# Two-stage graph attention on eight cores: the stage change in a new order on all engines

## The chip, the cores and the metric

The kernel runs on the 8 cores of one Trainium2 chip. Each core has a matrix engine (PE, with its weight loads PEld), a vector engine (DVE), a scalar engine (ACT), a general engine (POOL) and a queue processor (SP) that issues DMAs. The metric is the time of one execution in microseconds (us), that of the slowest core. Engines run their own instruction streams in order, and meet by semaphores.

## The reference

128 graphs of 128 nodes with 384 features, in float32; each core takes 16 graphs. A first block of two graph-attention layers and a second block of one are each applied to a normalised input and added to x:

```python
h = relu(layernorm(x));  x = x + L0(h, adj)     # first block, two layers
h = relu(layernorm(x));  x = x + L1(h, adj)     # second block

# L0, for each of its two layers l
u = (h @ (h W_left).T * triu(adj) + h @ (h W_right).T * triu(adj, 1).T) / sqrt(384)
e = exp(u) * adj
ctx = (e / (sum(e) + 1e-10)) @ (h W_lin + b_lin)
h = relu((ctx - mean) / (std + 1e-3) * ln_a + ln_b)

# L1
p = softmax(h @ h.T / sqrt(384)) * adj;  attn = p / (sum(p) + 1e-10)
ctx = upper(attn) @ (h W_left + b_left) + diag(attn) * (h W_self + b_self)
      + lower(attn) @ (h W_right + b_right)
out = relu(layernorm(ctx) * gamma + beta)
```

## The kernel before

**Stages.** `l0_phase` is stage one, `l1_phase` stage two; each is one block with a program for every engine, and all engines meet between the blocks. The 16 graphs of a core go through in four groups of G = 4 graphs. Tiles have 128 partitions (nodes or features). Float32 products are made of three reduced-precision ones: every operand is split into `hi` (a cast on ACT) and `lo` (original less `hi`, on DVE or POOL), and PE adds hi·hi, hi·lo and lo·hi.

**Stage one.** A and B are the two layers. The list `order` is written out by hand and gives PE's steps: `turn` (12 transposes of the normalised input into `ht`), `project` (`pt`, six pieces through three banks `pp`), `values` (graph by graph), `scores` (in two halves of two graphs) and `context` (one product per graph, reading `eu_hi`, `eu_lo`, `val_hi`, `val_lo`). Layer A of group t and layer B of group t - 1 alternate; t = LAST = 3 is the last round, and B's group LAST comes after the loop. Behind it, `turn(A, groups)` turns stage two's first group, which is read back from the scratch tensor `x2` into `xin` and centred by `centre(2, LAST + 1, ...)`. Every engine's calls around this are likewise written out: `turned`, `last_exponential` and `last_e_high` on ACT; `turned_low`, `last_scores`, `last_mask_exp`, `last_e_low`, `values_out` and `last_values_low` on DVE; `masks`, `sigma_inverse` and `values_low` on POOL. Stage two's three weight matrices are loaded, cast and split here as weights 6, 7 and 8 (`weights_high`, `weights_low`). SP stores `x2` (L305) behind `residual` (L704), waits until it is stored, loads `xres` (L311), and then the adjacencies `adj_tr` and `adj_n` (L243, L244), from which `masks` makes `m_left` and `m_right`.

**Left over from stage one.** Two pieces of its last groups are finished inside stage two's first rounds. `before_*` is group 2: `before_bias` (POOL), the first affine step `before_c * scale + bias` (ACT, L1322), times a1 (`before_times_a`, POOL L1631), plus b1 (`before_plus_b`, POOL L1638), and the residual on DVE (L1488), which waits for `before_step` 5 and lets SP store `x2`'s group 2. `tail_*` is group 3: `tail_divided` (ACT, L1341), its moments on DVE, then inverse, times a1, plus b1.

**Stage two.** In round t PE makes the scores (L1240), the values LEFT, RIGHT and SELF for each of four graphs through four banks, turns the cross scores (L1252), turns the next group (L1277), and makes four contexts. DVE copies values out (L1398), sums the scores, multiplies by the masks (`masked`, L1438 and L1439), takes the next group's moments (`moments(FRONT)`, L1384), makes `et_lo` (L1452), the diagonal (L1444), the next group's `ht_lo` (L1497) and the contexts out (L1407). POOL makes `val_lo` (L1699), the inverse for the next group (`front_inverse`, L1652 and following) and the masks from `adj_tr` (L1706). The last round has an order of its own.

```python
for t in range(groups):             # PE, stage two
    iteration(t)                    # scores, values, turn, contexts
before_bias()                       # POOL, stage two
before_times_a()
pool.wait_ge(consts_set, 1)
masks(0)
before_plus_b()
```

Of the kernel before, what the change touches and what calls it, by code (L numbers as in the profile page):

```python
# [32 lines left out]
P = 128  # L33
# [18 lines left out]
def l0_phase(nc, kept, x, adj, adj_t, w_left, w_right, w_lin_t, b_lin, ln_cols, ln_a1, ln_b1, l1_consts, l1_weights, adj_diag, x2):  # L52
# [10 lines left out]
    with ExitStack() as ctx:  # L63
# [26 lines left out]
        adj_tr = [sb(f"adj_tr{s}", [P, G, S]) for s in (A, B)]  # L90
# [78 lines left out]
        for t in range(1, groups):  # L169
# [9 lines left out]
            else:  # L179
# [4 lines left out]
                  ("values", B, LAST, (0,)), ("turn", A, groups, ()), ("scores", B, LAST, ()),  # L184
# [53 lines left out]
        def _(sp):  # L238
# [76 lines left out]

            sp.wait_ge(l1_consts_loaded, 16 * (len(l1_consts) + 1))
# [120 lines left out]
        def _(act):  # L437
            def turned(s, g):


                for k in range(KC):
                    bank, full, empty, use = bank_of("ht", s, g, k)

                    act.wait_ge(full, use)
                    affine = {} if s == A else {"scale": cols[:, 0, k:k + 1], "bias": cols[:, 1, k:k + 1]}
                    hi = act.activation(ht_hi[set_of(s, g)][:, k, :], bank[:], ACT.Relu, **affine)
                    if s == A:
                        hi.then_inc(ht_hi_ready, 1)
                    else:
                        act.activation(ht[set_of(s, g)][:, k, :], bank[:], ACT.Relu, **affine).then_inc(empty, 1)  # L450
# [127 lines left out]
            for j in ALL:  # L578
                pt_high(B, LAST, (j,))
                if j in (0, 1):  # L580
                    weights_high(6 + j)
                elif j == KC - 1:
                    context_out(B, LAST - 1)
                elif j == KC:
                    context_scale(B, LAST - 1)
            weights_high(8)
            val_high(B, LAST, (0,))
            turned(A, groups)
            last_exponential(0)
            last_e_high(0)  # L590
            val_high(B, LAST, (1,))
            last_exponential(1)
            val_high(B, LAST, (2,))
            last_e_high(1)
# [4 lines left out]
        def _(dve):  # L599
# [188 lines left out]
            for t in range(1, groups):  # L788
# [36 lines left out]
                else:  # L825
# [7 lines left out]
                    centre(2, t + 1, xin, z_ready[A])  # L833
# [4 lines left out]
                    values_out(B, t - 1, (1, 2, 3))  # L838
                    residual(t - 2)
# [3 lines left out]
            for j in ALL:  # L843
                pt_low(B, LAST, (j,))
                if j in (0, 1):
                    weights_low(6 + j)
                elif j == KC - 1:
                    inverse_sums(B, LAST - 1)
            values_out(B, LAST, (0,))
            moments(B, LAST - 1, c[B], c_scaled[B])  # L850
            weights_low(8)
            last_scores(0)
            turned_low(A, groups, (0,))
            last_mask_exp(0)
            turned_low(A, groups, (1,))
            last_e_low(0)
            values_out(B, LAST, (1,))
            last_scores(1)
            values_out(B, LAST, (2,))
            last_mask_exp(1)  # L860
            values_out(B, LAST, (3,))
            last_e_low(1)
# [4 lines left out]
        def _(pool):  # L867
# [118 lines left out]
            masks(B, LAST)  # L986
            sigma_inverse(B, LAST - 1)
            values_low(B, LAST, (0, 1, 2))


def l1_phase(nc, kept, x, x2, adj_t, out):
# [11 lines left out]
    with ExitStack() as ctx:  # L1003
# [25 lines left out]
        adj_tr = sb("adj_tr", [P, G, S])  # L1029
# [32 lines left out]
        x_loaded, xres_loaded, adj_loaded, tail_loaded = sem("x_loaded"), sem("xres_loaded"), sem("adj_loaded"), sem("tail_loaded")  # L1062
# [100 lines left out]
        def _(sp):  # L1163
            def iteration(t):
                if t < groups - 2:
                    if t >= 1:

                        wait_front(sp, t - 1)
                    sp.dma_start(xin[:], x_g[t + 1]).then_inc(x_loaded, 16)
                if t == 0:  # L1170
                    sp.dma_start(adj_tr[:], adj_t_g[0]).then_inc(adj_loaded, 16)
# [128 lines left out]
        def _(act):  # L1300
# [14 lines left out]

            def iteration(t):
                table = jobs(t)
                if t == 0:

                    act.wait_ge(before_step, 2)  # L1320
                    for i in range(G):
                        z = act.activation(before_c[:, i, 0:H], before_c[:, i, 0:H], ACT.Identity,  # L1322
                                           scale=before_inv[:, 3, i:i + 1], bias=before_inv[:, 2, i:i + 1])
                    z.then_inc(before_step, 1)
                for half in range(2):
# [4 lines left out]
                    act.copy(u_cross[:, 2 * half:2 * half + 2, :], cross).then_inc(cross_copied, 1)  # L1330
                for i in range(G):
# [5 lines left out]
                if t == 0:  # L1337

                    act.wait_ge(tail_rsum_step, 2)
                    for i in range(G):  # L1340
                        divided = act.activation(tail_c[:, i, 0:H], tail_c[:, i, 0:H], ACT.Copy, scale=tail_rsum[:, 1, i:i + 1])  # L1341
                    divided.then_inc(tail_divided, 1)
                highs = [job[1:] for job in value_order(t) if job[0] == "val" and job[1] != SELF]
                for n_done, (w, i) in enumerate(highs):
                    if n_done == (1 if t < groups - 1 else 2):

                        act.wait_ge(et_masked, t + 1)
                        act.copy(et_hi[:], et[:]).then_inc(et_hi_ready, 1)
# [271 lines left out]
        def _(pool):  # L1620
# [89 lines left out]
            def iteration(t):  # L1710
# [5 lines left out]
                front_inverse(t)  # L1716
                for i in range(G):
                    value_low(RIGHT, i, t)
# [62 lines left out]
            before_times_a()  # L1781
# [3 lines left out]
            before_plus_b()  # L1785
# [5 lines left out]
def build(nc, x, adj, adj_t, adj_diag, l0_w_left, l0_w_right, l0_w_lin_t, l0_b_lin, l0_ln_cols, l0_ln_a1, l0_ln_b1,  # L1791
# [4 lines left out]
    with ExitStack() as ctx:  # L1796
        def sb(name, shape, dt=F32):
# [9 lines left out]
            **{name: ctx.enter_context(nc.semaphore(name)) for name in ("x2_stored", "out_stored", "last_stored", "final_stored")},  # L1807
            "adj_diag": sb("adj_diag", [P, x.shape[0]]),
            "ident": sb("ident", [P, P]),
# [59 lines left out]
```

## Time and profile before

| | |
|---|---|
| median of 3 runs | 352.05 us (351.77 to 352.09) |
| the profiled execution | 351.98 us |
| its span, first to last instruction, slowest core (core 3) | 350.3 us |
| spans of the 8 cores | 348.9 to 350.3 us |
| mean granted clock of the cores | 0.982 to 0.990 |
| busy time of PE, DVE, ACT, POOL on core 3 | 329.6, 268.9, 168.7, 214.6 us |
| stage one ends, stage two begins | near 227.8 us |

The span is what the profile can explain; the time of an execution has 1.7 us more. Busy time counts an instruction from start to end, and PE's weight loads overlap its products. The clock is the share of full speed that was granted to PE.

### The profile page before, as it was taken

The numbers are of one execution on the slowest core, as the hardware profiler recorded it, in microseconds if no ns is written. First come the engines' busy times: TensorE is split into PE (matmuls) and PEld (weight loads), VectorE is DVE, ScalarE is ACT, GpSimd is POOL, SyncE is SP. The second block draws the span as 40 slices with busy tenths as digits, with TensorE's granted clock in tenths as the row PEclk, the third lists the DMA queues.
The fourth block names the chain that finished last, engine by engine and source line by source line (L and its number), as shares of the span: only waits on it lengthen the run. The fifth ranks groups of instructions, "written<-read, shape, count | busy, mean of one in ns | idle before, by whom it ended". The sixth has DMA issues, their size and how long they took to land. (4 is left out here: it accounts for less than half of the span.)

```text
span 350.3 us, 5271 instructions; the slowest of 8 cores (348.9 to 350.3 us)
## 1 busy us (share of the span) xinstructions
PE 329.6 (94%) x1893; PEld 304.5 (87%) x1893; DVE 268.9 (77%) x572; ACT 168.7 (48%) x329; POOL 214.6 (61%) x252
## 2 busy tenths in 40 slices
PE   7999999999999999999999999799999999998860
PEld 7889889889889889889888889798989999997860
DVE  4778766657557667847778778839999889999997
ACT  1536464545348344447462595574407606716120
POOL 4025462503820993805976525459958998998984
PEclk9999999999999999999999999999999999999995
DMA  7973360100760000176000570041263000250213
GB/s 174 259 196 108 92 209 3 38 22 3 127 138 1 0 2 0 42 191 200 27 1 2 159 196 21 0 122 30 91 183 119 18 14 1 93 180 0 92 67 113
DMA packets 27338, 29.19 MB, mean 83 GB/s; under 512 B 1328, under 2 KB 27056, under 8 KB 27312
## 3 DMA queue, kind: packets, MB, share of 16 engines
q1 hardware_dynamic: 27168, 28.65, 29.2%
q8 instruction: 15, 0.25, 0.3%
q10 hardware_dynamic: 144, 0.20, 0.2%
q14 instruction: 11, 0.09, 0.1%
HBM read 23.34 MB, written 5.51 MB: 82 GB/s over the span
## 5 line engine op out<-in xcount | busy, mean ns | idle before, releaser
L641 DVE TENSOR_TENSOR pt_lo<-pp,pt_hi 128x512 fp32r<-128x512 f32 x48 | 32.6, 685 | 29.4 <-ACT pt_hi L458 29.3
L911 POOL TENSOR_TENSOR val_lo<-val,val_hi 128x384 fp32r<-128x384 f32 x31 | 30.2, 983 | 37.0 <-ACT val_hi L465 36.4
L458 ACT CAST pt_hi<-pp 128x512 fp32r<-128x512 f32 x48 | 28.1, 586 | 50.5 <-PE pp L356 50.5
L1228 PE MATMUL l_pq<-kept_w_hi,ht_split 128*128 128x384 f32 x144 | 49.3, 342 | 1.1 <-DVE l_val L1398 1.1
L1229 PE MATMUL l_pq<-kept_w_lo,ht_split 128*128 128x384 f32 x144 | 48.4, 336 | 0.0
L1230 PE MATMUL l_pq<-kept_w_hi,ht_split 128*128 128x384 f32 x144 | 48.4, 336 | 0.0
L1699 POOL TENSOR_TENSOR l_val_lo<-l_val,l_val_hi 128x384 fp32r<-128x384 f32 x32 | 32.6, 1043 | 2.6 <-ACT l_val_hi L1305 2.6
L465 ACT CAST val_hi<-val 128x384 fp32r<-128x384 f32 x32 | 16.1, 513 | 32.7 <-DVE val L654 32.5
L1228 PEld LDWEIGHTS l_pq<-kept_w_hi,ht_split 128*128 128x128 f32 x144 | 27.1, 188 | 2.4 <-DVE l_val L1398 2.4
L1229 PEld LDWEIGHTS l_pq<-kept_w_lo,ht_split 128*128 128x128 f32 x144 | 27.1, 188 | 0.0
L1230 PEld LDWEIGHTS l_pq<-kept_w_hi,ht_split 128*128 128x128 f32 x144 | 27.1, 188 | 0.0
L884 POOL TENSOR_TENSOR m_right<-adj_n,after 128x512 f32<-128x512 f32 x8 | 10.9, 1362 | 25.4 <-DMA adj_n<-in_adj 25.4
L919 POOL TENSOR_TENSOR eu<-um 128x512 f32<-128x512 f32 x7 | 10.0, 1431 | 24.8 <-DVE um L666 24.8
L654 DVE TENSOR_TENSOR val<-pq,bias 128x384 f32<-128x384 f32 x32 | 16.9, 550 | 6.5 <-PE pq L356 6.5
L354 PE MATMUL pp<-ht_hi_a,kept_w_hi 128*128 128x512 f32 x54 | 21.3, 394 | 0.0
L356 PE MATMUL pp<-ht_hi_a,kept_w_lo 128*128 128x512 f32 x54 | 21.3, 394 | 0.0
L355 PE MATMUL pp<-ht_lo_a,kept_w_hi 128*128 128x512 f32 x54 | 21.3, 394 | 0.0
L355 PE MATMUL pp<-ht_split,w_hi 128*128 128x512 f32 x54 | 21.1, 390 | 0.0
L356 PE MATMUL pp<-ht_split,w_lo 128*128 128x512 f32 x54 | 21.1, 390 | 0.0
L354 PE MATMUL pp<-ht_split,w_hi 128*128 128x512 f32 x54 | 21.0, 389 | 0.0
L1305 ACT CAST l_val_hi<-l_val 128x384 fp32r<-128x384 f32 x32 | 14.8, 509 | 12.9 <-DVE l_val L1398 12.9
L1398 DVE TENSOR_TENSOR l_val<-l_pq,l_bias 128x384 f32<-128x384 f32 x32 | 16.3, 544 | 2.9 <-PE l_pq L1230 2.9
(232 smaller groups left out, 1056.9 us busy)
## 6 DMA issues: line engine op xcount, KB each, us to landing
xres<-in_x SPq DMA_DIRECT2D x4, 768.0 KB, 6.6
xin<-x_scratch SPq DMA_DIRECT2D x4, 768.0 KB, 7.1
xin<-in_x SPq DMA_DIRECT2D x3, 768.0 KB, 10.2
x_scratch<-xres SPq DMA_DIRECT2D x3, 768.0 KB, 3.8
adj_tr<-in_adj_t SPq DMA_DIRECT2D x8, 256.0 KB, 5.7
adj_n<-in_adj SPq DMA_DIRECT2D x8, 256.0 KB, 7.7
l_xres<-x_scratch SPq DMA_DIRECT2D x2, 768.0 KB, 7.9
out<-l_xres SPq DMA_DIRECT2D x2, 768.0 KB, 4.2
```

The costliest lines, as they stand in the source:

```text
L354: pe.matmul(out, l_hi, r_hi, start=(n == 0), stop=False)
L355: pe.matmul(out, l_hi, r_lo, start=False, stop=False)
L356: mm = pe.matmul(out, l_lo, r_hi, start=False, stop=(n == last))
L458: act.copy(pt_hi[:, m, w, :], bank[:]).then_inc(pt_hi_ready[s], 1)
L641: dve.tensor_tensor(pt_lo[:, m, w, :], bank[:], pt_hi[:, m, w, :].bitcast(F32), ALU.subtract).then_inc(empty, 1)
L654: dve.tensor_tensor(val[:, i, :], bank[:, 0:H], bias[:, s, :], ALU.add).then_inc(empty, 1)
L911: pool.tensor_tensor(val_lo[:, i, 0:H], val[:, i, :], val_hi[:, i, 0:H].bitcast(F32), ALU.subtract).then_inc(val_lo_ready[s], 1)
L1228: pe.matmul(out_ap, l_hi, r_hi, start=(n == 0), stop=False)
L1229: pe.matmul(out_ap, l_hi, r_lo, start=False, stop=False)
L1230: mm = pe.matmul(out_ap, l_lo, r_hi, start=False, stop=(n == last))
L1398: dve.tensor_tensor(out_buf[:, i, 0:H], bank[:, 0:H], bias[:, w, :], ALU.add).then_inc(empty, 1)
L1699: pool.tensor_tensor(val_lo[w][:, i, 0:H], val[w][:, i, :], val_hi[w][:, i, 0:H].bitcast(F32), ALU.subtract).then_inc(val_lo_ready, 1)
```

## The change

- Stage one, end: the scores of B's last group go ahead of the turn of stage two's first group. ACT and DVE follow: both halves of `last_scores`, `last_exponential` and `last_mask_exp` first, then the chunks of the turn one by one between the values. Weight 8 is cast and split between two pieces of the last projection.
- Stage one, round LAST: DVE centres `xin` behind the values instead of ahead of the centring of `c`.
- Stage one, POOL: `val_lo` of graph 0 goes ahead of `sigma_inverse`.
- Stage two's first adjacency and its second group of x are loaded by SP at the end of stage one; `adj_tr` is one buffer for both stages.
- Stage two, POOL: `masks(0)` goes ahead of `before_times_a`, and `before_plus_b` behind `front_inverse(0)`.
- Stage two, ACT: the affine step of `before_*` is split around the cross copies, and `tail_divided` goes behind the first `val_hi`.

```diff
     order += [("project", B, LAST, HALVES[0]), ("context", B, LAST - 1, ()), ("project", B, LAST, HALVES[1]),
-              ("values", B, LAST, (0,)), ("turn", A, groups, ()), ("scores", B, LAST, ()),
+              ("values", B, LAST, (0,)), ("scores", B, LAST, ()), ("turn", A, groups, ()),
               ("values", B, LAST, (1, 2, 3)), ("context", B, LAST, ())]
 # SP, end of stage one
         load_adj(B, LAST)
+        sp.wait_ge(e_ready[A], groups)
+        sp.dma_start(kept["adj_tr"][:], adj_t_g[0]).then_inc(kept["adj_ready"], 16)
+        wait_turned(A, groups)
+        sp.dma_start(xin[:], x2_g[1]).then_inc(kept["x_ready"], 16)
 # ACT, end of stage one
             elif j == KC - 1:
                 context_out(B, LAST - 1)
+                weights_high(8)
             elif j == KC:
                 context_scale(B, LAST - 1)
-        weights_high(8)
         val_high(B, LAST, (0,))
-        turned(A, groups)
         last_exponential(0)
+        last_exponential(1)
         last_e_high(0)
+        turned(A, groups, (0,))
+        last_e_high(1)
         val_high(B, LAST, (1,))
-        last_exponential(1)
+        turned(A, groups, (1,))
         val_high(B, LAST, (2,))
-        last_e_high(1)
+        turned(A, groups, (2,))
         val_high(B, LAST, (3,))
 # DVE, round LAST of stage one
                 pt_low(B, t - 1, ALL[KC:])
-                centre(2, t + 1, xin, z_ready[A])
                 centre(A, t, c[A], z_ready[B])
                 values_out(B, t - 1, (0,))
                 masked(B, t - 1)
                 turned_low(B, t)
                 values_out(B, t - 1, (1, 2, 3))
+                centre(2, t + 1, xin, z_ready[A])
                 residual(t - 2)
                 e_low(B, t - 1)
 # DVE, end of stage one
             elif j == KC - 1:
                 inverse_sums(B, LAST - 1)
+            elif j == KC:
+                weights_low(8)
         values_out(B, LAST, (0,))
         moments(B, LAST - 1, c[B], c_scaled[B])
-        weights_low(8)
         last_scores(0)
-        turned_low(A, groups, (0,))
+        last_scores(1)
         last_mask_exp(0)
-        turned_low(A, groups, (1,))
+        last_mask_exp(1)
         last_e_low(0)
         values_out(B, LAST, (1,))
-        last_scores(1)
+        last_e_low(1)
+        turned_low(A, groups, (0,))
         values_out(B, LAST, (2,))
-        last_mask_exp(1)
+        turned_low(A, groups, (1,))
         values_out(B, LAST, (3,))
-        last_e_low(1)
         last_values_low()
         turned_low(A, groups, (2,))
 # POOL, end of stage one
         masks(B, LAST)
+        values_low(B, LAST, (0,))
         sigma_inverse(B, LAST - 1)
-        values_low(B, LAST, (0, 1, 2))
+        values_low(B, LAST, (1, 2))
 # stage two: the buffer, and SP
-        adj_tr = sb("adj_tr", [P, G, S])
+        adj_tr = kept["adj_tr"]
-                if t < groups - 2:
-                    if t >= 1:
-                        wait_front(sp, t - 1)
+                if 1 <= t < groups - 2:
+                    wait_front(sp, t - 1)
                     sp.dma_start(xin[:], x_g[t + 1]).then_inc(x_loaded, 16)
-                if t == 0:
-                    sp.dma_start(adj_tr[:], adj_t_g[0]).then_inc(adj_loaded, 16)
 # ACT, round 0 of stage two (before_centre is the old loop over given graphs)
                     act.wait_ge(before_step, 2)
+                    before_centre((0, 1))
                 for half in range(2):
                     ...
+                if t == 0:
+                    before_centre((2, 3)).then_inc(before_step, 1)
 # and the division of tail_c from behind the exponentials to behind the first val_hi:
                 for n_done, (w, i) in enumerate(highs):
+                    if t == 0 and n_done == 1:
+                        act.wait_ge(tail_rsum_step, 2)
+                        ...
+                        divided.then_inc(tail_divided, 1)
 # POOL, stage two
                 front_inverse(t)
+                if t == 0:
+                    before_plus_b()
                 for i in range(G):
                     value_low(RIGHT, i, t)
 ...
             before_bias()
-            before_times_a()
             pool.wait_ge(consts_set, 1)
             masks(0)
-            before_plus_b()
+            before_times_a()
```

## Rows read from the trace of the kernel before

**Rows 1.** One page, core 3: the span; busy time and share of PE

```profile
span 350.3 us, 5271 instructions; the slowest of 8 cores (348.9 to 350.3 us)
...
PE 329.6 (94%) x1893; PEld 304.5 (87%) x1893; DVE 268.9 (77%) x572; ACT 168.7 (48%) x329; POOL 214.6 (61%) x252
```

**Rows 2.** Waits of PE over the span, core 3: total, times, longest us

```profile
PE pq L354 <- DVE eu_lo L732: 1.2, 1, 1.2
...
PE pp L345 <- DVE c L618: 0.7, 1, 0.7
```

**Rows 3.** Timelines, end of stage one, core 3: start us, duration us, instructions, [idle before, releaser]

```profile
212.25 1.29 POOL L884 TENSOR_TENSOR m_right<-adj_n,after 128x512 f32<-128x512 f32 x1 [8.96 <-DMA adj_n<-in_adj]
...
212.97 1.47 PE L345 MATMUL pp<-ident,xin 128*128 128x128 f32 x12
...
215.91 1.32 DVE L686 TENSOR_TENSOR kept_w_lo<-ht_a,kept_w_hi 128x1152 fp32r<-128x1152 f32 x1
...
224.65 0.99 DVE L732 TENSOR_TENSOR eu_lo<-eu,eu_hi 128x256 fp32r<-128x256 f32 x1
...
225.56 0.55 DVE L710 TENSOR_TENSOR val_lo<-val,val_hi 128x384 fp32r<-128x384 f32 x1
...
226.31 0.34 PE L354 MATMUL pq<-val_hi,eu_hi 128*128 128x386 f32 x1
...
226.51 1.01 ACT L498 COPY c<-pq 128x386 f32<-128x386 f32 x2 [0.56 <-PE pq L356]
```

**Rows 4.** Timelines, entry of stage two, core 3

```profile
227.84 1.68 PE L1240 MATMUL l_pp<-ht_split 128*128 128x256 f32 x12 [0.83 <-PEq L63]
...
230.92 3.63 POOL L1631 TENSOR_TENSOR c<-c,a 128x384 f32<-128x384 f32 x4 [2.62 <-ACT c L1322]
...
233.93 2.12 ACT L1341 ACTIVATE c<-c,l_tail_rsum 128x384 f32<-128x384 f32 x4
...
235.54 1.22 POOL L1706 TENSOR_SCALAR_AFFINE_SELECT l_m_lr<-l_adj_tr 128x512 f32<-128x512 f32 x2 [0.99 <-DMA l_adj_tr<-in_adj_t]
...
236.73 4.53 POOL L1638 TENSOR_TENSOR c<-c,b 128x384 f32<-128x384 f32 x4
...
236.87 1.42 DVE L1438 TENSOR_TENSOR l_et<-l_e,l_m_lr 128x512 f32<-128x512 f32 x1 [2.84 <-POOL l_m_lr L1706]
...
241.21 3.64 POOL L1699 TENSOR_TENSOR l_val_lo<-l_val,l_val_hi 128x384 fp32r<-128x384 f32 x4
...
244.81 1.18 POOL L1652 TENSOR_TENSOR l_inv<-l_mv,num 128x4 f32<-128x4 f32 x1
...
248.18 2.05 DVE L1488 SCALAR_TENSOR_TENSOR xres<-c,xres 128x1536 f32<-128x1536 f32 x1
...
256.86 1.67 PE L1240 MATMUL l_pp<-ht_split 128*128 128x256 f32 x12 [0.61 <-DVE ht_split L1497]
```

**Rows 5.** Core 4: its span, and two score groups of PE; core 0: one DVE row

```profile
core 4: 349.7 us, clock 0.989
...
228.24 1.66 PE L1240 MATMUL l_pp<-ht_split 128*128 128x256 f32 x12 [0.83 <-PEq L63]
...
256.31 1.67 PE L1240 MATMUL l_pp<-ht_split 128*128 128x256 f32 x12 [0.60 <-DVE ht_split L1497]
...
247.24 2.47 DVE L1488 SCALAR_TENSOR_TENSOR xres<-c,xres 128x1536 f32<-128x1536 f32 x1
```

**Rows 6.** Timeline of DVE, 185 to 203 us, core 3

```profile
185.12 3.87 DVE L618 TENSOR_SCALAR xin<-xin,mv_in,inv_in 128x384 f32<-128x384 f32 x4
...
188.91 1.64 DVE L618 TENSOR_SCALAR c<-c,mv_a,inv_a 128x384 f32<-128x384 f32 x4
...
197.63 2.26 DVE L704 SCALAR_TENSOR_TENSOR xres<-c,xres 128x1536 f32<-128x1536 f32 x1
...
201.73 0.84 DVE L671 TENSOR_TENSOR eu_lo<-eu,eu_hi 128x512 fp32r<-128x512 f32 x1 [1.84 <-ACT eu_hi L475]
```

**Rows 7.** Timeline of POOL, late in stage two, core 3

```profile
286.05 5.33 POOL L1154 TENSOR_TENSOR l_zc<-l_zc,l_beta 128x384 f32<-128x384 f32 x4
```

More of the change, by code:

```diff
@@ L89, in l0_phase @@
         adj_n = [sb(f"adj_n{s}", [P, G, S]) for s in (A, B)]
-        adj_tr = [sb(f"adj_tr{s}", [P, G, S]) for s in (A, B)]
+        adj_tr = [kept["adj_tr"], sb("adj_tr_b", [P, G, S])]
         m_left = [sb(f"m_left{s}", [P, G, S]) for s in (A, B)]
@@ L437, in _, with turned @@
         def _(act):
-            def turned(s, g):
-                for k in range(KC):
+            def turned(s, g, chunks=range(KC)):
+                for k in chunks:
                     bank, full, empty, use = bank_of("ht", s, g, k)
@@ L1061, in l1_phase @@
         consts_set = sem("consts_set")
-        x_loaded, xres_loaded, adj_loaded, tail_loaded = sem("x_loaded"), sem("xres_loaded"), sem("adj_loaded"), sem("tail_loaded")
+        x_loaded, adj_loaded = kept["x_ready"], kept["adj_ready"]
+        xres_loaded, tail_loaded = sem("xres_loaded"), sem("tail_loaded")
         x2_stored, out_stored = kept["x2_stored"], kept["out_stored"]
@@ L1314, in centre, with before_centre @@
                         z.then_inc(z_ready[n], 1)
+            def before_centre(graphs):
+                for i in graphs:
+                    z = act.activation(before_c[:, i, 0:H], before_c[:, i, 0:H], ACT.Identity,
+                                       scale=before_inv[:, 3, i:i + 1], bias=before_inv[:, 2, i:i + 1])
+                return z
             def iteration(t):
@@ L1320, in iteration @@
                     act.wait_ge(before_step, 2)
[L1321 to L1324, printed above, removed]
+                    before_centre((0, 1))
                 for half in range(2):
@@ L1336, in iteration @@
                 ex.then_inc(e_ready, 1)
[L1337 to L1342, printed above, removed]
                 highs = [job[1:] for job in value_order(t) if job[0] == "val" and job[1] != SELF]
                 for n_done, (w, i) in enumerate(highs):
+                    if t == 0 and n_done == 1:
+                        act.wait_ge(tail_rsum_step, 2)
+                        for graph in range(G):
+                            divided = act.activation(tail_c[:, graph, 0:H], tail_c[:, graph, 0:H], ACT.Copy,
+                                                     scale=tail_rsum[:, 1, graph:graph + 1])
+                        divided.then_inc(tail_divided, 1)
                     if n_done == (1 if t < groups - 1 else 2):
@@ L1806, in build @@
             "inv": sb("inv_b", [P, 4, G]),
-            **{name: ctx.enter_context(nc.semaphore(name)) for name in ("x2_stored", "out_stored", "last_stored", "final_stored")},
+            **{name: ctx.enter_context(nc.semaphore(name)) for name in ("adj_ready", "x_ready", "x2_stored", "out_stored", "last_stored", "final_stored")},
             "adj_diag": sb("adj_diag", [P, x.shape[0]]),
+            "adj_tr": sb("adj_tr", [P, G, P]),
             "ident": sb("ident", [P, P]),
```

## The prediction

> **What bounds the kernel now.** I read the page first: PE is busy 94% of the span [rows 1]. Then PE's waits: no long ones; of the small ones two lie at or ahead of the stage change [rows 2]. So the change can give at most those few gaps, plus whatever another engine loses there. Next I read the timelines of all engines from 185 to 260 us on the slowest core, core 3. As mark M I take the start of the second stage's first score matmul, 227.84 there [rows 4].
>
> The end of stage one: PE stops for 1.18 us in the last context because `eu_lo` of the second half comes late; it is done at 225.64, the fourth context's product starts at 226.31, ACT copies the results until 227.52, and M follows 0.3 us later [rows 2, 3]. The entry of stage two: DVE's two mask products (L1438, L1439) start at 236.87 = M + 9.03. The exponentials had ended at 233.93 = M + 6.1, where ACT goes on to L1341; the masks were ready only at 236.8, because POOL first multiplied by a1 (L1631, waiting for ACT's centring) and then stood for the adjacency's DMA [rows 4]. From 236.87 DVE has no idle time until the next group's `ht_lo` is done, and that releases PE at 256.86, M + 29.02 [rows 4]. From there to the end of the span are 350.3 - 256.86 = 93.44 us.
>
> Is core 3 typical? Core 4 has the latest M, 228.24. Its next scores start at 256.31, only 28.07 behind M, as there no DMA was waited for; from them to its end are 349.7 - 256.31 = 93.39 [rows 5]. So the remainder is the same on both, and core 3 is slowest only by its late adjacency. A change that cures this takes the slowest core down to core 4, 0.6 us, and no further by that alone. I therefore work the sum on core 4: new span = its M + entry + 93.39.
>
> **Part 1, end of stage one.** The scores now go ahead of the turn. The turn's row says 1.47 us with its last product's tail, so PE's stream moved on after 1.2 to 1.3 [rows 3]; the scores gain that and PE's total stays. `weights_low(8)` (1.32 us of DVE at 215.91) goes between two `pt_lo` pieces, where DVE stood waiting for ACT; its cover there is that idle time of over 1 us, and without it 1.3 us would lie on the path to the scores. DVE's first score product comes at about 216.0 for 217.15, both exponentials are out by 219.4, both `eu_lo` by about 221.4 for 225.64. Late next is graph 3's value: PE ends it near 223.4, unchanged; then value out, `val_hi` on ACT and `val_lo` on DVE, each like the last one's 0.55 or a little less, with the hops between them: `val_lo` is ready at 225.2 to 225.3 for 226.11 [rows 3]. The fourth context starts at 225.3 for 226.31. Gain 1.0; from both sides 0.6 (a piece of the new DVE order slips) and 1.2. The masks of this group wait for `adj_n`, landed at 212.25; the product takes 1.29, and the select behind it no more than stage two's pair of selects, 1.22 [rows 3, 4]: ready by 214.8, wanted at 216.0. Sigma's inverse is one instruction later on POOL, but it waited for the moments anyway: nothing, as its cover is DVE's work until 216.
>
> **Part 2, the centring moved behind the values (t = LAST).** The centring of `xin` took 3.87 us beside POOL's `plus_b`, the same four instructions on `c` took 1.64 behind it [rows 6]. Now the centring of `c` comes first, in that slot: it ends at about 189.0 for 190.55. PE waited 0.67 for it at 190.60 [rows 2]: upper end, 0.67 gained. What it costs: the centring of `xin` now lies between the values and the residual (L704), at 196.7, beside POOL's mask product and two `val_lo`. The residual began at 197.63 and took 2.26; behind it `eu_lo` started at 201.73 after 1.84 idle, ended at 202.57, and PE's context was due at 203.0, at 202.3 with PE ahead [rows 6]. The added 1.64 fits that idle time; blocked by POOL's three instructions it becomes 3 to 4, `eu_lo` ends at 202.0 to 203.6, and PE waits 0 to 1.3. Net between +0.67 and -0.6; I take +0.1. SP stores `x2` behind this residual and issues `xres`, then the adjacencies: these land some 2 us later, the masks come by 216.8 instead of 214.8 and would be up to 0.8 late for DVE at 216.0. That shift dies in the 1 to 2 us of slack ahead of graph 3's value: nothing. SP now also issues two loads, 256 and 768 KB, behind `adj_n`; they start when its own are out and are wanted only at M + 1 and M + 10.
>
> The mark moves up by 1.0 + 0.1 = 1.1 (0.4 to 1.6).
>
> **Part 3, entry of stage two.** No DMA is issued at M any more, and the masks (1.22 us) are POOL's first work after two small products: ready at M + 1.8, wanted at M + 6.2. ACT splits its four centrings around the two cross copies, so the second half ends at M + 3.7; PE turns the cross scores 0.2 earlier, and `times_a` runs from M + 3.7 for 3.6 to 4.5 us (rows: 3.63 and 4.53) [rows 4]. The mask products then start at M + 6.2 rather than 9.03, beside it, and take 2.7 as before: end M + 8.9. ACT has the divisions done by then (2.12 us, put behind the first `val_hi`), and casts `et_hi` until M + 10.
>
> DVE is now 2.8 us ahead of core 3, but does not keep it: its residual L1488 needs `plus_b`, and that has moved behind POOL's inverse. POOL: LEFT `val_lo` 1 to 3 from M + 10.5 at 0.91 (3.64 for four) to 13.2; front inverse 1.9 us where nothing blocks it (2.8 where its first step was blocked, 1.18 instead of about 0.2) to 15.1; `plus_b` between 3.63 and 4.53, and `et_lo` falls on it, so 4.6: M + 19.7 [rows 4]. DVE is through the tail's moments at M + 18.8 to 19.4 and waits for POOL. Residual at M + 19.8, where it was M + 20.34 on core 3. From it to the next scores were 256.86 - 248.18 = 8.68 [rows 4]: entry = 19.8 + 8.7 = 28.5. Bounds: PE's own work, 28.07 less the 0.6 idle in core 4's row and some 0.1 to 0.5 of smaller waits, 27.0 to 27.4; above, a fully blocked inverse (+0.9) and a blocked residual (L1488 took 2.47 on core 0 for 2.05 here): 29.5 at worst, 28.9 with one of them [rows 4, 5].
>
> How soon `plus_b` ends hangs on how much DVE and POOL hold each other up. By the rows a mask product beside POOL takes 1.42, and `xin`'s centring 3.87 for 1.64, so I count a POOL instruction into each [rows 4, 6]. The Trainium skill (SBUF — State Buffer, "Who interferes with whom") says that DVE and GpSimd lock one shared port pair for whole instructions, for DVE with two SBUF inputs or in a two-port mode; the trace agrees, 1.42 and 3.87 being a wait for a running instruction plus the bare time. By a view without this lock the mask products would end 1.3 us sooner and so would `plus_b`. That case is the first rival below.
>
> **Sum.** Core 4: 228.24 - 1.1 + 28.5 + 93.39 = 349.03 for the span of 350.3, so -1.27. The profiled execution took 351.98, 1.68 more than its span: 350.7. It stands 0.07 below the median of the runs: 350.8. Of the 1.27, 0.6 is the DMA wait that only core 3 had and 1.1 the earlier mark; 0.4 goes back to POOL, as core 4's entry grows from 28.07 to 28.5.
>
> **Rivals.**
> 1. POOL keeps ahead and the residual waits for nothing: PE is then the bound with entry 27.4. 228.24 - 1.1 + 27.4 + 93.39 = 347.9, a time of 349.7. For it: little of DVE's work beside `val_lo` has two SBUF inputs. Against: `et_lo` and the masks do.
> 2. The moved centring eats the gain: the blocked `xin` centring holds `eu_lo` and with it PE's context at 203, and late `adj_n` masks do the rest; M gains 0.4. 228.24 - 0.4 + 28.5 + 93.39 = 349.7, time 351.5, no measurable change. For it: POOL has three instructions ready just there, and four centrings lost 3.87 - 1.64 = 2.2 us beside POOL before [rows 6]; three of them lose 1.7 here, less 0.4 of slack. By the rule of the Trainium skill (the same section) each may hold one of DVE's for its whole length; the 3.87 agrees.
> 3. POOL becomes the bound and the kernel slower. The place is `plus_b` behind the inverse. Late in the stage the same kind of `plus_beta` took 5.33 [rows 7]. With that, with the three LEFT lows, the inverse and `times_a` all blocked at each step, the residual starts at up to M + 23.5: entry 32.2, span 352.7, time 354.5. It decides from M + 21.1 on, where the span is 350.3 again; by M + 21.8 it is measurably slower.
> 4. Nothing that counts: another core gets a late transfer in stage one or two, and the slowest keeps its 350.3. Against it: the early loads have 10 us and more of slack.
>
> **How the numbers follow.** A measurement tells a difference from about 0.2%, 0.7 us: 351.35 to 352.75 is no change. The forecast 350.8 has 0.50, rival 1 0.17, rival 2 0.17, of which 0.07 fall below 351.35, rival 3 0.09, rival 4 0.07. So faster 0.74, same 0.17, slower 0.09. Leaving out the far part of rival 3 and of rival 1, the range is 349.7 to 351.8.
>
> **What would show it.** The fourth context's product 1.0 us nearer to the last `pt_lo`, and no DVE `eu_lo` wait of PE; `c`'s centring ahead of PE's turn with no 0.67 wait; masks of stage two at M + 1.8 and mask products at M + 6.2 on every core; the tail's residual (L1488 before) waiting for POOL's `plus_b` until about M + 19.7; scores at M + 28.5. Wrong would be: a new PE wait for `eu_lo` at 202; masks of the last group released by `adj_n` behind 217; that residual without a POOL wait (rival 1) or later than M + 21 (rival 3); a remainder other than 93.4.

## The result, and the profile after

The changed kernel takes 351.19 us in the median of 15 runs (350.70 to 351.77), the kernel before, timed beside it, 351.82 in its median of 15. The ratio is 0.9982, with a 95% interval of 0.9975 to 0.9990. So the change is real but small, 0.6 us or 0.18%, just inside the band of 0.2% that the prediction counted as no change; as a time, 351.19 lies below the 351.35 where that band ends, since the kernel before is 0.2 lower here than when the forecast was made. The forecast, 350.8 against 352.05, said twice as much. Ratios, here and below, leave out much longer executions, like the one of 385.32 us among these 15 of the kernel before; on the chip of r5 to r8 its other times lie in two groups, 351.3 to 352.0 (13) and 352.7 to 353.8 (10), so those four ratios are the roughest. The profiled execution took 351.19 us, with spans of 348.7 to 349.5; core 3 is the slowest again.

The page of the profile after, its span line and the busy time of the engines, for [rows 1]:

```profile
span 349.5 us, 5271 instructions; the slowest of 8 cores (348.7 to 349.5 us)
...
PE 328.5 (94%) x1893; PEld 303.7 (87%) x1893; DVE 269.7 (77%) x572; ACT 168.8 (48%) x329; POOL 212.7 (61%) x252
```

PE's waits on that core (who for whom, total, times, longest us), for [rows 2]:

```profile
PE pp L340 <- DVE xin L762: 1.3, 1, 1.3
PE pq L359 <- DVE eu_lo L678: 0.9, 1, 0.9
...
PE l_pp L1247 <- DVE ht_split L1510: 0.6, 1, 0.6
...
PE l_pq L1235 <- DVE l_own L1411: 0.4, 1, 0.4
```

Two waits of [rows 2] are gone: the 1.2 us for the last group's `eu_lo` and the 0.7 for `c`'s centring. A new one has come, 0.9 us for `eu_lo` at L678, in round LAST. The next timelines show where. They have the start, the duration, the instruction, and in brackets the idle time ahead of it with its releaser.

The timelines of DVE, POOL and PE in round LAST, core 3 after, for [rows 6]:

```profile
185.42 3.85 DVE L625 TENSOR_SCALAR c<-c,mv_a,inv_a 128x384 f32<-128x384 f32 x4
...
196.88 4.27 DVE L625 TENSOR_SCALAR xin<-xin,mv_in,inv_in 128x384 f32<-128x384 f32 x4
201.07 1.75 DVE L711 SCALAR_TENSOR_TENSOR xres<-c,xres 128x1536 f32<-128x1536 f32 x1
202.74 0.68 DVE L678 TENSOR_TENSOR eu_lo<-eu,eu_hi 128x512 fp32r<-128x512 f32 x1
...
197.48 1.41 POOL L932 TENSOR_TENSOR eu<-eu,adj_tr_b 128x512 f32<-128x512 f32 x1
198.85 2.08 POOL L919 TENSOR_TENSOR val_lo<-val,val_hi 128x384 fp32r<-128x384 f32 x2
...
203.47 0.44 PE L359 MATMUL pq<-val_hi,eu_hi 128*128 128x386 f32 x1 [0.95 <-DVE eu_lo L678]
```

The centring of `xin` takes 4.27 us where the same four instructions took 1.64 with POOL out of the way [rows 6]. It pushes the residual from 197.6 to 201.1 and `eu_lo` from 201.7 to 202.7, and PE stands for it.

The end of stage one, POOL, DVE, PE and ACT of core 3 after, for [rows 3]:

```profile
215.58 1.29 POOL L892 TENSOR_TENSOR m_right<-adj_n,after 128x512 f32<-128x512 f32 x1 [14.65 <-DMA adj_n<-in_adj]
...
217.50 0.42 DVE L672 TENSOR_TENSOR um<-pq,m_left 128x256 f32<-128x256 f32 x1 [0.91 <-POOL m_left L893]
...
224.35 0.56 DVE L661 TENSOR_TENSOR val<-pq,bias 128x384 f32<-128x384 f32 x1 [0.40 <-PE pq L361]
225.49 0.56 DVE L717 TENSOR_TENSOR val_lo<-val,val_hi 128x384 fp32r<-128x384 f32 x1 [0.58 <-ACT val_hi L470]
...
213.40 0.34 PE L361 MATMUL pq<-w_hi,ht_lo_a 128*128 128x384 f32 x1
213.77 0.35 PE L359 MATMUL pq<-pt_hi,ht_hi_a 128*128 128x256 f32 x1
...
226.15 0.41 PE L359 MATMUL pq<-val_hi,eu_hi 128*128 128x386 f32 x1 [0.25 <-issue]
...
226.95 0.48 ACT L503 COPY c<-pq 128x386 f32<-128x386 f32 x1 [0.35 <-PE pq L361]
```

`adj_n` lands 3.3 us later than in [rows 3] (215.58 for 212.25), and DVE waits 0.91 us for the masks made of it. That wait is made good before 224.35, where DVE waits for PE again.

The entry of stage two, PE, POOL and DVE of core 3 after, for [rows 4]:

```profile
227.75 1.67 PE L1247 MATMUL l_pp<-ht_split 128*128 128x256 f32 x12 [0.83 <-PEq L63]
...
228.16 1.23 POOL L1719 TENSOR_SCALAR_AFFINE_SELECT l_m_lr<-adj_tr 128x512 f32<-128x512 f32 x2
231.37 4.08 POOL L1644 TENSOR_TENSOR c<-c,a 128x384 f32<-128x384 f32 x4 [1.98 <-ACT c L1325]
...
237.75 2.66 POOL L1712 TENSOR_TENSOR l_val_lo<-l_val,l_val_hi 128x384 fp32r<-128x384 f32 x3 [0.87 <-ACT l_val_hi L1312]
240.37 0.20 POOL L1665 TENSOR_TENSOR l_inv<-l_mv,num 128x4 f32<-128x4 f32 x1
...
242.17 4.62 POOL L1651 TENSOR_TENSOR c<-c,b 128x384 f32<-128x384 f32 x4
246.76 5.19 POOL L1712 TENSOR_TENSOR l_val_lo<-l_val,l_val_hi 128x384 fp32r<-128x384 f32 x4
...
233.92 0.81 DVE L1451 TENSOR_TENSOR l_et<-l_e,l_m_lr 128x512 f32<-128x512 f32 x1 [0.30 <-ACT l_e L1347]
234.65 1.35 DVE L1452 TENSOR_TENSOR l_et<-l_e,l_m_lr 128x512 f32<-128x512 f32 x1
...
240.82 0.56 DVE L1411 TENSOR_TENSOR l_val<-l_pq,l_bias 128x384 f32<-128x384 f32 x1 [0.66 <-PE l_pq L1237]
242.39 0.56 DVE L1411 TENSOR_TENSOR l_val<-l_pq,l_bias 128x384 f32<-128x384 f32 x1 [1.00 <-PE l_pq L1237]
...
246.83 2.56 DVE L1501 SCALAR_TENSOR_TENSOR xres<-c,xres 128x1536 f32<-128x1536 f32 x1 [0.22 <-POOL c L1651]
...
256.01 1.66 PE L1247 MATMUL l_pp<-ht_split 128*128 128x256 f32 x12 [0.60 <-DVE ht_split L1510]
```

The masks no longer wait for a DMA, and the mask products start at 233.92, M + 6.17, instead of M + 9.03. Yet PE's next scores come only 0.76 us nearer to M. Of DVE's lead, 1.66 us go into two waits for PE's value products (0.66 and 1.00); the residual starts at M + 19.08 for 20.34, the last 0.22 spent waiting for `plus_b`; and then it takes 2.56 us for 2.05.

**Three pieces.** Cores and executions differ in when they get to this place, so I compare within a core. S is the start of DVE's first centring in round LAST (185.12 before, 185.42 after on core 3). The three pieces are S to M, M to the next group's scores (the entry), and from there to the end (the rest). On core 3 before they are 42.72, 29.02 and 93.44 us; after, 42.33, 28.26 and 93.49, the last by the rounded spans. With S 0.30 later the sum is 0.30 - 0.39 - 0.76 + 0.05 = -0.80, the change of its span. Over the 8 cores before, S to M was 42.66 to 42.72 and the entry 27.97 to 28.26, with core 3 alone at 29.02; after, 42.28 to 42.35 and 28.24 to 28.27. So the entry of a typical core has gained nothing; only the core with the late adjacency has. The rest is 93.4 to 93.6 on all cores of all kernels here, so the first two pieces and S say all.

### The profile page after: what moved, and what is told of

Same layout as the page of the kernel before. It is cut to its first block and busy times, and to the rows that moved or that the text cites. A ratio compares the mean times of both kernels' runs of the same rounds, so it can differ in the third digit from the quotient of the medians.

```text
span 349.5 us, 5271 instructions; the slowest of 8 cores (348.7 to 349.5 us)
## 1 busy us (share of the span) xinstructions
PE 328.5 (94%) x1893; PEld 303.7 (87%) x1893; DVE 269.7 (77%) x572; ACT 168.8 (48%) x329; POOL 212.7 (61%) x252
## 5 line engine op out<-in xcount | busy, mean ns | idle before, releaser
L360 PE MATMUL pp<-ht_split,w_hi 128*128 128x512 f32 x54 | 21.1, 390 | 0.0
L361 PE MATMUL pp<-ht_split,w_lo 128*128 128x512 f32 x54 | 21.1, 390 | 0.0
```

The lines of the kernel that those rows point to most:

```text
L360: pe.matmul(out, l_hi, r_lo, start=False, stop=False)
L361: mm = pe.matmul(out, l_lo, r_hi, start=False, stop=(n == last))
```

## The experiments

Ratios are to the kernel before on the same chip. The pieces are those of the profiled execution.

| kernel | S to M | entry | ratio, 95% interval |
|---|---|---|---|
| before | 42.66 to 42.72 | 27.97 to 28.26, one core 29.02 | 1 |
| changed | 42.28 to 42.35 | 28.24 to 28.27 | 0.9982, 0.9975 to 0.9990 |
| r1 changed, again | 42.29 to 42.32 | 28.25 to 28.32 | 0.9977, 0.9968 to 0.9986 |
| r2 centring back | 41.99 to 42.03 | 28.24 to 28.28 | 0.9972, 0.9961 to 0.9983 |
| r3 centring alone | 43.00 to 43.14, two cores 43.6 | 28.01 to 28.35, one core 29.22 | 1.0022, 1.0013 to 1.0032 |
| r4 centring split | 41.12 to 41.17, one core 42.18 | 28.26 to 28.28 | 0.9955, 0.9939 to 0.9971 |
| r5 end alone | 41.99 to 42.03 | 27.99 to 28.86 | 0.9977, 0.9959 to 0.9995 |
| r6 loads alone | 42.68 to 42.74 | 27.01 to 27.06, two cores 27.8 | 0.9977, 0.9956 to 0.9999 |
| r7 plus_b ahead | 41.08 to 41.18, two cores 42.0 | 27.35 to 27.38 | 0.9909, 0.9883 to 0.9934 |
| r8 filled | 41.1, three cores 42.0 to 42.1 | 26.66 to 26.69 | 0.9913, 0.9888 to 0.9937 |
| r9 changed, plus_b ahead | 42.28 to 42.36 | 27.34 to 27.40 | 0.9952, 0.9938 to 0.9966 |
| r10 best | 41.08 to 41.15 | 26.67 to 26.69 | 0.9900, 0.9887 to 0.9914 |

**r1, the changed kernel once more**, as the base for the next three.

> The changed kernel itself, as the base on this chip. S is the start of DVE's first centring in round LAST of stage one, M the start of stage two's first scores. Theory C (the moved centring costs more than it gives: PE waits 0.95 us for eu_lo at 203 us) and rival D (the reordered end of stage one itself gives only 0.4, whatever the centring does) both expect what was seen: S to M 42.3 us for 42.7 before, 0.6 us faster than before.

Its pieces are those of the first execution within 0.05 us, and its ratio agrees.

**r2, the changed kernel with the centring of `xin` back where it was.**

```diff
+                centre(2, t + 1, xin, z_ready[A])
                 centre(A, t, c[A], z_ready[B])
 ...
                 values_out(B, t - 1, (1, 2, 3))
-                centre(2, t + 1, xin, z_ready[A])
                 residual(t - 2)
```

> The changed kernel with xin's centring put back ahead of c's. Theory C: the context's 0.95 us wait for eu_lo goes, the turn's 0.67 us wait returns, adj_n lands 2 to 3 us earlier; S to M 42.0, so 0.3 to 0.4 us faster than the changed kernel, 1.0 faster than before. Rival D: S to M 42.3 or more, not faster than the changed kernel, as only the 0.67 wait returns and the late eu_lo had been hidden by later waits.

Theory C held: S to M is 42.01 in the mean of the cores instead of 42.30, so the move costs 0.3 us net. PE's wait for `c` is back (first row, core 7). The ratios of r1 and r2 are 0.0005 apart with overlapping intervals, so the time alone doesn't show a step of this size; the pieces do, on all 8 cores.

```profile
191.26 1.53 PE L350 MATMUL pp<-ident,c 128*128 128x128 f32 x12 [0.65 <-DVE c L625]
```

**r3, the kernel before with that move alone.** The diff is the inverse of r2's.

> The kernel before with nothing but xin's centring moved behind the values. Theory C: PE's 0.67 us wait at the turn is gone, 0.95 us for eu_lo and 0.1 of restart come in its place, S to M 43.1: 0.3 to 0.5 us slower than before. Rival D: S to M 42.1 to 42.7, the same or 0.6 faster than before.

It is slower: 353.1 us in the median for 352.11, and 0.8 us by the ratio, more than the 0.3 to 0.5 expected. Six cores lose the 0.3 of r2's comparison or little more, 43.0 to 43.1 for 42.7. Cores 3 and 7 lose 0.9: there `adj_n`, which SP issues behind the later residual, comes too late for the old order, and its masks hold DVE up. Core 3 of r3, PE and POOL; the first wait and the last were 0.00 and 1.18 before:

```profile
203.20 0.45 PE L354 MATMUL pq<-val_hi,eu_hi 128*128 128x386 f32 x1 [0.93 <-DVE eu_lo L671]
...
214.99 1.30 POOL L884 TENSOR_TENSOR m_right<-adj_n,after 128x512 f32<-128x512 f32 x1 [14.33 <-DMA adj_n<-in_adj]
216.24 1.82 POOL L885 TENSOR_SCALAR_AFFINE_SELECT m_left<-adj_tr 128x512 f32<-128x512 f32 x1
...
226.62 0.44 PE L354 MATMUL pq<-val_hi,eu_hi 128*128 128x386 f32 x1 [1.78 <-DVE eu_lo L732]
```

**r4, the changed kernel with the centring of `xin` in three pieces, where DVE stood waiting for ACT** in the last projection. `centre_next` is the old centring for the graphs given.

```diff
                 values_out(B, t - 1, (1, 2, 3))
-                centre(2, t + 1, xin, z_ready[A])
                 residual(t - 2)
 # end of stage one, behind the pieces j of the last projection
                     inverse_sums(B, LAST - 1)
+                    centre_next((0,))
                 elif j == KC:
                     weights_low(8)
+                elif j == KC + 1:
+                    centre_next((1, 2))
+                elif j == KC + 2:
+                    centre_next((3,)).then_inc(z_ready[A], 1)
```

> The changed kernel with xin's centring taken out of round LAST and put graph by graph into DVE's idle gaps of the last projection (graph 0 behind the inverse sums, graphs 1 and 2 behind the fifth pt_lo, graph 3 behind the sixth), where POOL only waits. Theory C: c's centring keeps its early place, no PE wait at the turn and none for eu_lo, the residual and adj_n come about 3 to 4 us earlier; each graph takes 0.4 us and no pt_lo is late by more than 0.1. S to M 41.3: 1.0 us faster than the changed kernel, 1.6 faster than before. Rival D: 0.3 or less faster than the changed kernel.

Theory C held again. Seven cores come to M 41.1 us behind S, 1.2 us ahead of the changed kernel: neither wait is left. Core 0 gets only to 42.18. Its middle piece meets POOL's mask work, which starts when `adj_n` lands, there at S + 25.1, and the next `pt_lo` comes late enough for PE to stand 1.07 us; on core 1 `adj_n` lands at S + 26.0, when the middle piece is done. The first two rows are core 0, the third is core 1:

```profile
210.26 2.04 DVE L633 TENSOR_SCALAR xin<-xin,mv_in,inv_in 128x384 f32<-128x384 f32 x2
...
210.09 1.29 POOL L904 TENSOR_TENSOR m_right<-adj_n,after 128x512 f32<-128x512 f32 x1 [8.00 <-DMA adj_n<-in_adj]
```

```profile
211.07 0.86 DVE L633 TENSOR_SCALAR xin<-xin,mv_in,inv_in 128x384 f32<-128x384 f32 x2
```

**r5, the end of stage one alone:** `order`, and the parts of the diff headed "end of stage one" for ACT, DVE and POOL, on the kernel before; no early loads, no moved centring, stage two as before (the kept buffer for `adj_tr` exists, but stage two doesn't read it).

> The kernel before with the reordered end of stage one alone (scores ahead of the turn, weight 8 inside the projection, val_lo of graph 0 ahead of sigma's inverse); the centring, the loads and all of stage two as before. Theory E (this order is worth 0.7 us by itself): S to M 42.0 for 42.7 before, entry as before (28.0 on most cores, up to 29 where the adjacency is late), 0.6 to 0.8 us faster than before. Rival F (the loads out of the stage change give what the kernel gained): S to M 42.5 or more, no measurable change.

Theory E held: S to M is 42.01 in the mean, the same as in r2, so the new order at the end is worth 42.70 - 42.01 = 0.69 us by itself, on every core. The entry is as before, and depends on the adjacency's DMA: 27.99 to 28.86, as the mask products start between M + 7.99 and M + 8.89.

**r6, the two loads and the masks alone:** on the kernel before, SP's two loads, the kept `adj_tr`, and in stage two

```diff
+            masks(0)
             before_times_a()
-            masks(0)
             before_plus_b()
```

> The kernel before with only the two early loads and the masks as POOL's first work in stage two; before_times_a and before_plus_b follow each other as before, ACT's order as before. Theory E: S to M 42.7, mask products at M + 6.2, but the entry only 27.7 to 28.1 on all cores, since DVE's lead meets PE's values, so the slowest core gains 0.4 to 0.6 us where its adjacency was late and the others almost nothing. Rival F: entry 27.4 or less on every core, 0.6 us or more on each and 1 us or more in the time.

Theory E's entry missed and rival F's held: 27.02 on six cores, 1.0 us and more below before. The time followed only in part, 0.8 us by a ratio whose interval reaches 0.9999. The spans of the profile are 347.9 to 349.7, and the two longest belong to cores that reached M at 229.1, nearly 1 us behind the latest core before, from a late S of 186.4, while cores 4 and 6 lost 0.8 of the entry with PE at a lower clock (below). The late S comes from far ahead of anything that r6 changes: from 24 to 38 us cores 0 and 1 had a mean granted clock of 0.81, the other six 1.00. The window of core 0 (busy time of PE, PEld, DVE, ACT, POOL, then the granted clock, DMA share, GB/s):

```profile
24.00:38.00 14.00, 14.00 (x88) 13.88 (x87) 9.51 (x17) 7.39 (x11) 8.31 (x8) 0.81 0.33 101
```

The times of r6 lie in two groups too, 350.2 to 351.5 (5) and 352.2 to 353.0 (6), each 0.8 to 0.9 us in the mean below its fellow of the kernel before. POOL and DVE of core 5, on which nothing of that happened:

```profile
234.66 4.42 POOL L1645 TENSOR_TENSOR c<-c,b 128x384 f32<-128x384 f32 x4
239.04 3.63 POOL L1706 TENSOR_TENSOR l_val_lo<-l_val,l_val_hi 128x384 fp32r<-128x384 f32 x4
...
246.80 2.46 DVE L1495 SCALAR_TENSOR_TENSOR xres<-c,xres 128x1536 f32<-128x1536 f32 x1
```

**r7, r4 with `before_plus_b()` straight behind `before_times_a()`,** so ahead of the values and of the inverse.

> The kernel with the split centring (r4) and before_plus_b put back directly behind before_times_a, so ahead of LEFT val_lo and the front inverse. Theory P (its place behind the inverse costs the entry): the residual starts at M + 18.8 without a wait for POOL and is blocked less, RIGHT val_lo end 1.5 us earlier, entry 27.7 for 28.26, 0.5 us faster than r4. Rival Q (DVE's own chain sets the entry): only the 0.22 us wait goes, the front inverse comes 4 us later and the turn of the next group is near its limit; entry 28.0 to 28.4, the same as r4.

Theory P was right, and the entry came out lower than it said, 27.36: 0.9 us less than in r4. S to M is 41.1 on six cores and 42.0 on two, for r4's reason: the middle piece took 1.84 and 1.93 us there and 0.86 on the six.

**r8, r7 with POOL's `front_inverse(0)` ahead of the LEFT `val_lo`, and DVE's `moments(TAIL)` between RIGHT 1 and 2,** where DVE waited for PE.

> As r7, and in round 0 of stage two the front inverse goes ahead of LEFT val_lo on POOL, and DVE takes the tail's moments (2.3 us) between the values out of RIGHT 1 and RIGHT 2, where it stood 1.7 us waiting for PE. Theory Q: this fills the idle time of the chain that sets the entry, the residual starts at about M + 17.3, entry 27.0 to 27.4 with PE the bound; 0.9 us faster than r4, 349.3 where r4 had 350.2. Theory P: as r7, entry 27.7, since RIGHT val_lo and the diagonal's blocking by POOL stay.

The entry is 26.68, lower than expected, another 0.7. The time is that of r7, so theory Q held for the entry and missed for the time, 349.76 us in the median for 349.3: three cores had 42.0 to 42.1 from S to M this time, and the slowest core of the profile, core 2 with 348.2, is one of them with a late S, 185.98, besides. Cores 2 and 3 had a mean granted clock of 0.81 from 21 to 36 us, as cores 0 and 1 in r6.

**r9, the changed kernel with `plus_b` ahead and nothing else.** It undoes one line of the change.

> The changed kernel with before_plus_b alone put back directly behind before_times_a. Theory P (its place behind the inverse pushes RIGHT val_lo 4.6 us back, beside DVE's residual and diagonal): S to M 42.3 as in the changed kernel, entry 27.4 for 28.26, 0.9 us faster than the changed kernel, about 350.3. Rival S (r7 gained for another reason, the early centring): entry 28.2, the same time as the changed kernel.

Theory P held: median 350.00 us for 351.69 before, ratio 0.9952 for the change's 0.9982. Its core 5:

```profile
235.64 3.97 POOL L1651 TENSOR_TENSOR c<-c,b 128x384 f32<-128x384 f32 x4
...
245.95 5.20 POOL L1712 TENSOR_TENSOR l_val_lo<-l_val,l_val_hi 128x384 fp32r<-128x384 f32 x4
...
246.54 2.06 DVE L1501 SCALAR_TENSOR_TENSOR xres<-c,xres 128x1536 f32<-128x1536 f32 x1
...
227.84 1.66 PE L1247 MATMUL l_pp<-ht_split 128*128 128x256 f32 x12 [0.83 <-PEq L63]
...
255.24 1.67 PE L1247 MATMUL l_pp<-ht_split 128*128 128x256 f32 x12 [0.64 <-DVE ht_split L1510]
```

The entry is 27.37 for 28.26. Of the 0.89, 0.38 is the residual's start (M + 18.70 for 19.08) and 0.5 its length (2.05 for 2.56). The length goes with where the residual falls among POOL's RIGHT `val_lo`: in the changed kernel POOL began one 0.07 us ahead of it (246.76 and 246.83), so DVE had nearly all of it to wait out, here 0.59 ahead (245.95 and 246.54). In the traces of the changed kernel, r9, r6 and the kernel before alike, the residual ends 1.6 us behind the end of the `val_lo` that POOL was in when it started (core 3: 247.76 and 249.39; core 5 of r9: 246.98 and 248.60). That this is the reason is read from the rows; no kernel shifts the one against the other alone.

**r10, r8 with the centring moved ahead of `adj_n`:** graphs 0 and 1 behind the sums' inverse, 2 and 3 behind `weights_low(8)`.

> As r8, with xin's four centrings in other gaps of the last projection: graphs 0 and 1 behind the inverse sums, 2 and 3 behind weight 8's lows, all before adj_n lands and POOL begins the masks. Theory L (in r4, r7 and r8 some cores had S to M 42.0 for 41.1, since their centring lay beside POOL's mask product, 2.04 for 0.86 us on core 0 of r4): S to M 41.1 on all eight cores, entry 26.7, 2.7 us faster than the changed kernel, 3.4 faster than before. Rival M (those cores were late by their adjacency or the clock alone): some cores still at 42.0 and the time as r8.

Theory L held: all 8 cores now come to M 41.08 to 41.15 us behind S, with entry 26.68. The median is 348.27 us for 351.69, ratio 0.9900: 3.4 us, faster than both kernels. Core 2, the slowest; both pairs are through before POOL's mask work:

```profile
206.49 0.84 DVE L633 TENSOR_SCALAR xin<-xin,mv_in,inv_in 128x384 f32<-128x384 f32 x2
209.42 0.86 DVE L633 TENSOR_SCALAR xin<-xin,mv_in,inv_in 128x384 f32<-128x384 f32 x2
...
211.85 1.28 POOL L901 TENSOR_TENSOR m_right<-adj_n,after 128x512 f32<-128x512 f32 x1 [9.36 <-DMA adj_n<-in_adj]
```

## Why the prediction was right in part and wrong in part

**The framing held.** PE is busy 94% of the span, the rest is 93.4 to 93.6, and the time is that of the slowest core's M plus its entry. What was thin is the choice of core 4 as the one to work on. Its M was the latest because its S was (185.54). S lies between 184.1 and 186.5 in the profiles here and shifts with the execution, so a span can be 1 us off with all three parts right; on core 3 it gave 0.30 away.

**Part 1, gain 1.0: the steps held but one, and the term was too big, 0.69** (r5, and r2). The wait for `eu_lo` is gone. On core 4 of r5, whose S is 185.33, DVE's first score product started at 216.10 for a predicted 216.0 with S 185.12, and `weights_low(8)` cost nothing. What failed is "graph 3's value: PE ends it near 223.4, unchanged". PE ended it 0.24 later, counted from S (the contexts begin at S + 38.41 on core 3 of r5, S + 38.17 before): the scores began 0.37 us behind the last value product where PE's other steps there are 0.17 apart (213.40 and 213.77 on core 3 after). The fourth context, started after 0.25 of idle, then took 0.41 for 0.34. Before, the turn stood between the last `pt_lo` and the scores that read it. That it hid this hand-over, now bare, is my reading; no kernel here isolates it.

**Part 2, +0.1: this is the step that failed; it costs 0.3** (r2 against r1; r3 against before, where it ends slower). Half of it came as predicted: centring `c` first takes away PE's 0.67 wait. The range for the other half, a new wait of 0 to 1.3, held too, with 0.95, but my +0.1 means a wait of 0.57, near its middle. That did not follow from my own terms. I had written "blocked by POOL's three instructions it becomes 3 to 4", and 196.7 plus 3 to 4, 2.26 for the residual and 0.84 for `eu_lo` is 202.8 to 203.8, a wait of 0.5 to 1.5 for a PE due at 202.3; the end at 0 belongs to a centring that is not blocked. It became 4.27, above the 4, and the wait still stayed at 0.95 only because the residual behind it took 1.75 for 2.26 and `eu_lo` 0.68 for 0.84. The wait of 0.95 less 0.67 is the 0.3. The Trainium skill (SBUF — State Buffer, "Who interferes with whom") has DVE and GpSimd taking turns on one shared port pair for whole instructions; the trace agrees at the centrings, 3.85 and 4.27 us beside POOL for 1.64 without, 2.04 for 0.86 in r4.

The late masks were judged rightly for the new order and not for the old: `m_left` was ready at about 217.5 and DVE's 0.91 wait was absorbed, but r3 shows two cores paying 0.6 for the same delay where `eu_lo` was the last to come.

**Part 3, entry 28.5: measured 28.26, by two errors that cancel, which is luck.** The masks (M + 1.6), the start of the mask products (M + 6.17) and `times_a` (4.08) came as worked out. The mask products took 2.1 us for 2.7, so LEFT `val_lo` 1 to 3 began at M + 10.0 for 10.5, and with an inverse of 1.8 for 1.9 `plus_b` started at M + 14.4 for 15.1, took the 4.6 allowed, and the residual began at M + 19.08 for 19.8. From there to the scores it was 9.18, not 8.7, because the residual took 2.56 beside POOL's RIGHT `val_lo`. The prediction had that as an upper bound (2.47 on core 0) and did not take it.

**What the prediction saw and did not weigh:** "0.4 goes back to POOL". It went back because of one line, `before_plus_b` behind the inverse. r9 puts a price on that line, 0.89 us of entry, more than all of Part 1; without it the change would have been worth 0.5%. The early loads and the masks first are worth about 1 us of entry on a typical core (r6), and in the changed kernel this line took most of it back. The rest is the 0.35 by which r9 stays behind r6, and the rows place it. ACT's split centring lets POOL begin `times_a` at M + 3.63 in r9 and M + 3.09 in r6 (core 5 of both), and the RIGHT `val_lo` begin at M + 18.11 and M + 16.96. DVE's four diagonal instructions behind the residual then take 2.97 us in r9 and 1.99 in r6, while the residual of r6 starts 0.22 later and takes 0.40 more: -0.98 + 0.22 + 0.40 = -0.36. No kernel changes ACT's order alone, so that it is the cause is read from these rows and not shown.

**The rivals.** Rival 2, with a chance of 0.17, came nearest: it had M's gain right, 0.4 (measured 0.39), and half of its mechanism (0.3 lost at the centring instead of 0.6, and the rest from Part 1), and its time is 0.5 below the kernel before where 0.6 was measured. Two of the signs that the prediction had named for being wrong appeared, and both belong to this rival: a new wait of PE for `eu_lo`, and masks of the last group ready behind 217 (217.50). Rival 1's entry of 27.4 is what r9 gives, but not the change, whose residual does wait. Its reason, that PE is then the bound, does not hold: r8 gets to 26.68 by filling DVE's and POOL's idle time. Rival 3 didn't happen; `plus_b` ended at M + 19.04, far from M + 21.1. Rival 4 didn't either: no core waited for the early loads.

**The sum.** At equal S, core 4 went by -0.40 + 0.20 (28.07 to 28.27) = -0.20, core 3 by -0.39 - 0.76 = -1.15. The kernel's time lies between them, at -0.6, which fits that the slowest core varies from one execution to the next. The forecast's -1.2 had 1.1 from M, of which 0.7 was not there.

## What to carry to other kernels

When an instruction group is moved on DVE, list what POOL runs at its new place and give the move the blocked duration, not the free one; then follow the delay to the next engine. It pays to look for the place where both are idle: against the place they had, the same four centrings cost 0.3 us net in one place and gained 0.9 in another. A wait removed is worth only what the next instruction in that chain doesn't hold back: here most of 1 us of early masks went into an addition put behind an inverse, and one line moved gave 0.89 back. Compare pieces between marks on one core first, since they show 0.3 us on all cores where the whole time can't.

## What the runs showed of the hardware

**PE's clock at the stage change.** The first scores of stage two took 1.66 to 1.68 us on most cores, but 2.5 to 2.9 on some: cores 0 and 6 before, 1, 4 and 6 in r3, 4 and 6 in r6. The 2 us windows of core 0 before show it (busy time of PE, PEld, DVE, ACT, POOL, then the granted clock, DMA share, GB/s):

```profile
225.00:227.00 2.00, 1.33 (x6) 0.99 (x6) 1.08 (x3) 1.29 (x3) 0.00 (x0) 1.00 0.00 0
227.00:229.00 2.00, 1.77 (x8) 1.80 (x9) 0.52 (x9) 1.27 (x3) 0.40 (x2) 0.51 0.21 15
229.00:231.00 2.00, 2.00 (x11) 2.00 (x10) 0.00 (x0) 1.75 (x5) 0.69 (x1) 0.64 0.96 358
231.00:233.00 2.00, 2.00 (x15) 1.96 (x14) 1.02 (x3) 0.00 (x0) 2.00 (x3) 1.00 0.49 151
```

The granted clock is 0.51 and 0.64 in the two windows from 227 to 231, so at its lower level, 1.2 GHz, for most of them, and then back at 2.4. What PE did before: it stood 1.19 us for `eu_lo`, ran the products of two graphs' contexts, and stood 0.83 at the stage change. All seven cores are in the three kernels that keep the 1.2 us wait, out of their 24; in the nine profiles without it, 72 cores, the first scores never took over 1.68. The timed executions say the same more roughly: a core's mean granted clock is 0.984 or less in 181 of 616 cases with the wait and in 19 of 544 without (a stretch like that of r6 at 24 us also brings the mean down to this). In r6 it cost cores 4 and 6 0.8 us of their entry. No run isolates which of the two gaps counts.

**The port pair and a landing DMA.** In r4, r7 and r8 the cores on which `adj_n` landed first (S + 25.0 to 25.7) reached M 0.9 to 1 us later than the others, since POOL's mask work began while DVE was centring. An early transfer is thus not always good; in r10, which takes the two apart in time, `adj_n` lands from S + 25.2 on and no core loses anything.

**A lower clock far from the change.** In two profiles a pair of cores had a mean granted clock of 0.81 over 14 us and more early in stage one, cores 0 and 1 of r6 from 24 us and cores 2 and 3 of r8 from 21, and their S came at 186.0 to 186.5 where the other six had 184.5 to 185.3. PE was busy throughout (14.00 of 14.00 us on core 0 of r6). No run here shows what brings it on, but it costs more than most of the steps compared above.
